# Wider clears between GpSimd's indirect transfers in a fused attention and mixture-of-experts layer

### Which function is being tuned?

```python
def _L0_ffn_ref(inputs, rw1, rb1, rw2, rb2, W1, b1, W2, b2):
    ...
    score = jax.nn.relu(xf @ rw1 + rb1) @ rw2 + rb2
    _, topi = jax.lax.top_k(score, TOP_K)
    mask = jnp.zeros(score.shape, bool).at[jnp.arange(T)[:, None], topi].set(True)
    gate = jax.nn.softmax(jnp.where(mask, score, -jnp.inf), axis=-1)
    out = jnp.zeros_like(xf)
    for e in range(N_EXPERTS):
        h = jax.nn.relu(xf @ W1[e] + b1[e])
        y = h @ W2[e] + b2[e]
        out = out + gate[:, e:e + 1] * y
...
x = x + ga * _L0_attn_ref(h, ...)
h = _layernorm(x, axis=-1) * (1 + cb) + sb
x = x + gb * _L0_ffn_ref(h, ...)
```

### What was edited?

The tile that is cleared grows from 240 to 440 columns of 128 rows. In the first three parts of the dispatch a clear still covers 240 columns; from the fourth part on (the parts count from 0, so `p` is 3) and in all of the scatters it covers 440.

```diff
-            unread = sm("unread", [P, 240])
+            unread = sm("unread", [P, 440])
...
+            NARROW, WIDE, WIDE_FROM = 240, 440, 3
...
-                def breath():
+                def breath(columns):
 
                     if breaths[0]:
                         e.wait_ge(p_br, breaths[0])
-                    e.memset(unread[:, :], 0.0).then_inc(p_br, 1)
+                    e.memset(unread[:, 0:columns], 0.0).then_inc(p_br, 1)
                     breaths[0] += 1
...
                         dispatch(e, r // 2, r % 2)
-                        breath()
+                        breath(NARROW if p < WIDE_FROM else WIDE)
                         if p == len(PARTS) - 1 and r % 2 == 1:
                             scatter(sent)
-                            breath()
+                            breath(WIDE)
                             sent += 1
                 for j in range(sent, NF):
                     scatter(j)
                     if j < NF - 8:
-                        breath()
+                        breath(WIDE)
```

### What did one profiled run look like?

The page is one execution under the profiler, slowest core; times in us unless marked ns, Lnnn a source line. Parts: engine busy times, 40 slices in busy tenths (PEclk is TensorE's granted clock), DMA queues, the critical chain, the costliest instruction groups (busy, mean ns, idle before and its releaser), DMA issues.

```text
span 500.5 us, 16706 instructions
## 1 busy us (share of the span) xinstructions
PE 428.9 (86%) x5299; PEld 339.9 (68%) x5299; DVE 367.7 (73%) x1026; ACT 348.6 (70%) x1521; POOL 371.4 (74%) x586
## 2 busy tenths in 40 slices
PE   6998888898888888888889997859899999998336
PEld 5565666666666666666655444859799999998236
DVE  6767999999999999999956665646855555546504
ACT  3677999999999999999966562515487776648100
POOL 6984855555678667886743888888988888888830
PEclk9999999999999999999989997979999999999859
DMA  8561000000000130030060122133332323217137
GB/s 219 123 184 49 14 12 12 13 11 14 13 13 13 24 108 13 12 93 13 9 196 12 48 68 76 49 106 98 105 95 72 95 83 89 80 56 241 49 119 218
DMA packets 61519, 36.54 MB, mean 73 GB/s; under 512 B 25806, under 2 KB 57334, under 8 KB 61306
## 3 DMA queue, kind: packets, MB, share of 16 engines
q1 hardware_dynamic: 55834, 25.83, 19.6%
q0 software_dynamic: 4352, 9.45, 5.5%
q10 hardware_dynamic: 1248, 0.20, 0.2%
HBM read 20.56 MB, written 14.88 MB: 71 GB/s over the span
## 4 chain that ended last, share of the span: by engine, by line
PE 36%; ACT 22%; DVE 19%; issue 12%; POOL 8%; DVEq 2%; DMA 0%; POOLq 0%; ACTq 0%
ACT pr L1034 22%; PE pAm L1958 10%; DVE nmax L1101 8%; PE pAm L1495 5%; PE pSpm L1966 4%; POOL y_scr L1670 4%; PE pScm L1966 4%; DVE oT L947 2%; PE pSpm L1502 1%; DVEq L1570 1%; POOL unread L1679 1%; PE pm L767 1%; PE pV L761 1%; PE pScm L1265 1%; PE pQ L754 1%
## 5 line engine op out<-in xcount | busy, mean ns | idle before, releaser
L1034 ACT ACTIVATE pr<-pS,nmax 128x136 f32<-128x136 f32 x512 | 184.9, 380 | 13.5 <-DVE nmax L1101 13.2
L1725 ACT ACTIVATE act<-pAm,w1t 128x128 f32<-128x128 f32 x288 | 82.7, 378 | 52.6 <-PE pAm L1958 52.6
L1034 ACT ACTIVATION_READ_ACCUMULATOR pr<-pS,nmax 128x1 f32 x512 | 108.6, 212 | 0.0
L1063 PE MATMUL pS<-kT,qbd 64*128 64x136 f32 x1024 | 93.8, 302 | 1.5 <-ACT pr L1034 1.2
L1958 PE MATMUL pAm<-hgT,w1t 128*128 128x128 f32 x576 | 80.4, 285 | 11.7 <-DVE w1t L1818 8.9
L1101 DVE TENSOR_REDUCE nmax<-pS 128x4 f32<-128x544 f32 x128 | 87.6, 684 | 2.1 <-PE pS L1067 1.4
L1109 DVE STREAM_TRANSPOSE prT<-pr 128x640 f32<-128x640 f32 x96 | 81.1, 845 | 8.7 <-ACT pr L1034 0.2
L1670 POOL DMA_INDIRECT y_scr<-ys,si x72 | 73.8, 1025 | 12.9 <-issue 11.4
L1958 PEld LDWEIGHTS pAm<-hgT,w1t 128*128 128x128 f32 x576 | 73.5, 200 | 13.2 <-DVE w1t L1818 10.1
L1063 PEld LDWEIGHTS pS<-kT,qbd 64*128 64x128 f32 x1024 | 68.3, 186 | 14.5 <-ACT pr L1034 1.1
L1635 POOL DMA_INDIRECT xs<-h_all,pos_i x64 | 65.8, 1028 | 11.2 <-issue 9.8
(11 more groups left out here) (304 smaller groups left out, 715.5 us busy)
## 6 DMA issues: line engine op xcount, KB each, us to landing
hg<-xs SPq DMA_DIRECT2D x72, 72.0 KB, 1.9
vbd<-v_scr SPq DMA_DIRECT2D x132, 16.0 KB, 1.8
v_scr<-h_all SPq DMA_DIRECT2D x8, 256.0 KB, 2.5
h_all<-y_scr SPq DMA_DIRECT2D x8, 256.0 KB, 4.8
w_all<-y_scr SPq DMA_DIRECT2D x8, 256.0 KB, 4.7
x_all<-in_L_attn_x SPq DMA_DIRECT2D x3, 512.0 KB, 6.3
w_all<-in_L_ffn_W SPq DMA_DIRECT2D x2, 768.0 KB, 5.0
w_all<-in_L_ffn_W SPq DMA_DIRECT2D x3, 512.0 KB, 5.5
```

Source lines behind the costliest of these rows:

```text
L1034: e.activation(pr[:, n, to:to + SPAN], scored(j, gi)[:, lo:lo + SPAN], ACT.Exp, bias=nmax[:, k:k + 1], scale=-1.0, accum_out=rs[u][:, k:k ...
L1063: e.matmul(scored(j, gi)[:, n * BANK + f * SPAN:n * BANK + (f + 1) * SPAN], qbd[j % RING][of_head, 2 * gi + f, :], kT[of_head, first:first ...
L1725: e.activation(ac(u)[:, k, :], pU[u % W][:, k, :], ACT.Relu, bias=w1t[u // 2 % 4][:, u % 2, FF + D + k:FF + D + k + 1]).then_inc(a_up.sem, 1)
```

### How fast was the old version?

| | us |
|---|---|
| median of 3 runs (lowest to highest) | 502.19 (501.34 to 502.51) |
| the profiled execution, its own time | 502.21 |
| its span in the profile | 500.5 |
| TensorE busy | 428.9 (86%) |
| GpSimd busy | 371.4 (74%) |
| VectorE busy | 367.7 (73%) |
| ScalarE busy | 348.6 (70%) |

### What happened to the run time?

Change in run time: +3.9%.

| | before | after |
|---|---|---|
| median, us (lowest to highest) | 501.96 (500.9 to 502.64) | 521.25 (519.68 to 523.5) |
| span of the profiled execution, us | 500.5 | 520.9 |
| ratio after / before, with its 95% interval | | 1.0386 (1.0364 to 1.0409) |

The kernel is slower by 19.3 us, 3.9%. The two profiled executions took 502.21 and 522.83 us, so their spans differ by a little more, 20.4 us.

What follows compares the result with a forecast made beforehand. GpSimd's unbroken sequence of transfers and clears was taken to bound the kernel up to the last scatter. 502.2 us plus 17 us for 96 clears longer by 0.18 us gave 519 us, range 514.5 to 522.5 us.

Steps and rivals of the forecast that it cites:

- GpSimd sets the end, without slack: From the fourth dispatch part to the last scatter, GpSimd's unbroken sequence sets the pace and cannot absorb a longer clear.
- 96 clears of 0.18 us, 17 us: Dispatch parts four and five and remaining scatters: 200 more columns add 0.18 us to each of 96 clears, 17 us.
- The price of a column: GpSimd's clears: 0.89 ns per column, from clears of 160 and 448 columns taking 222 and 479 ns.
- Longer gaps could only spare VectorE's copies some disturbance: VectorE's copies beside GpSimd's chain: longer gaps might disturb them less, but those copies don't set the end; no gain counted.
- a little contention saved: Whole kernel: a little less contention, or a column priced a little lower, would bring 515 us instead of 519 us.
- The experts are far enough ahead, so late result buffers cost nothing: TensorE's experts lead the scatters by 15.1 us, so later dispatches and later returned result buffers should cost nothing more.
- The other side: GpSimd's transfers may hide queue waits that longer clears overlap; transfers shorten, time stays at 502 us; chance of same 0.02.

### Why was the prediction right?

**GpSimd sets the end, without slack: right, and this is the main cause.** The forecast was that a longer clear is paid in full because GpSimd never waits between the fourth dispatch part and the last scatter. The idle time before the scatters is 12.9 us before and after, all of it gaps of 0.16 to 0.31 us; the stretch from the fourth part's first dispatch to the last scatter grew by 19.85 us, from 158.60 to 178.45 us, and the kernel by 19.3 us. With only the 40 clears of the dispatch loop wide the kernel took 509.8 us, with only the 56 behind the remaining scatters wide 512.35 us, against 502.2 us with none; the two losses, 1.6% and 2.1%, add up to the 3.86% of the whole change within its interval. With 40 columns in place of 240 in the same 96 clears it took 487.43 us. The length of the clears is shown to be the cause in both directions.

**96 clears of 0.18 us, 17 us: the term was a little small, and two errors in it offset each other.** It measured 18.2 us in the clears and 1.3 us in the transfers. The price of a column was taken from two clears of other tiles (222 ns at 160 columns, 479 ns at 448). An undisturbed clear of the chain grew from 0.313 us to 0.480 us (medians), 0.167 us and not 0.178 us: 96 x 0.167 = 16.0 us. What remains of the 18.2 us, 2.2 us, is disturbance, which the forecast left out. So the price was too high by 1 us and the disturbance was missing; that 17 us came so near is partly luck. In the kernel before 15 of the 96 clears were prolonged, to 0.55 us in the mean; in the changed kernel 27 were, to 0.70 us, and every one of them in either kernel overlaps a copy of VectorE that fetches the weights (`w1t`). Length alone doesn't set how many are: with 40 columns 22 of the 96 were prolonged, to 0.37 us in the mean, again each in such an overlap. Of the transfers longer than 1.0 us, 36 of 38 before and 31 of 38 after overlap a copy too, so their 1.3 us may be the same disturbance. VectorE pays as well: its 72 copies took 542 ns in the mean before and 594 ns after. Four instructions of the changed kernel show it from both sides (start, duration, engine):

```profile
448.24 0.48 POOL L1680 MEMSET unread<- 128x440 f32 x1
448.33 0.74 DVE L1819 COPY w1t<-w_all 128x644 f32 x1 [0.89 <-DVE ys L1835]
...
451.62 0.50 DVE L1819 COPY w1t<-w_all 128x644 f32 x1 [0.39 <-DVE ys L1835]
451.75 0.77 POOL L1680 MEMSET unread<- 128x440 f32 x1
```

In the first pair the clear began first, kept its 0.48 us, and the copy took 0.74 us; in the second the copy began first, kept its 0.50 us, and the clear took 0.77 us. There are 39 such overlaps of a clear and a copy in the changed kernel. The clear began first in 11, and took 0.48 to 0.49 us in all of them. The copy began first in 28, each time while the transfer ahead of the clear still ran: in three it kept its 0.50 us and the clear took 0.73 to 0.77 us, in 24 both were prolonged, the clear to 0.69 or 0.70 us.

The Trainium skill, "SBUF — State Buffer", section "Who interferes with whom", says that a VectorE copy in a two-port mode and a GpSimd instruction exclude each other, and that the one that starts first holds the shared ports to its end. These pairs agree as to which of the two keeps its time; the other lost less than the whole overlap, 0.24 us of 0.39 us in the first pair and 0.29 us of 0.37 us in the second. The profile does not show in which mode the copies ran. That the overlap is the cause of the 2.2 us is read from the trace; no run took the copies away.

**Longer gaps could only spare VectorE's copies some disturbance, and a little contention saved might bring 515 us: wrong in sign.** The copies took longer with the longer clears between the transfers, 594 against 542 ns in the mean. As far as the traces show, it reaches the end only by what it adds to GpSimd's own instructions, the 2.2 us above and perhaps the transfers' 1.3 us.

**The experts are far enough ahead, so late result buffers cost nothing: right in the time, though the stalls came.** ScalarE waited 15.7 us for the first half of the tokens, not 5.3 us, and TensorE stood 11.3 us behind it; VectorE also waited 4.8 us for a result buffer to come free. With the weighting of the first half moved behind the experts their last result came 17 us earlier, TensorE waited 33.7 us for the last scatter instead of 18.3 us, and the kernel took 521.23 us against 521.25 us. The margin held because the same clears that delayed the experts delayed the last scatter more: the experts' last result came 18.2 us later, at 483.4 us, and the last scatter 21.5 us later, at 502.3 us.

**The other side, that transfers hide a wait for a queue which a longer clear would overlap: didn't occur.** The scatters took 1.025 us in the mean before and 1.040 us after; they did not shorten.

### What carries over to other kernels?

Where an engine's timeline shows the same short gap between all of its instructions and the last engine of the chain waits for it, a filler instruction is work on the critical path: count the instances and multiply by the undisturbed difference, taken from the same instruction where it can be. Leave room for collisions with other engines, which added 2.2 us to 16.0 us here and whose number did not simply follow the length. Long new waits on other engines say nothing by themselves; move one out of the way and see whether the final wait takes up the gain, as it took 15.4 us of 17 us here. The price holds in the other direction only until the next engine sets the end: at 40 columns GpSimd spent 16.1 us less in its stretch, and already waited 7.1 us for results.

### What did the runs show of the hardware?

The undisturbed clears of the chain took 0.146 us at 40 columns, 0.313 us at 240 and 0.480 us at 440 (medians): 0.167 us for 200 columns more, both times. Clears that a copy of VectorE prolonged took 0.359, 0.532 and 0.692 us (medians): 0.21 to 0.22 us more at each length. So what counts is how many collide, 22, 15 and 27 of 96, and not how long each is. Between two indirect transfers the smallest is nearly free. In the last eight scatters, which have no clear between them, the gap is 0.30 us; with a clear it is the clear and 0.16 or 0.17 us more. From the start of one transfer to the start of the next it took 1.28 us with a clear of 40 columns (437.85 to 439.13 us in the run with 40 columns), and 1.27 us with none, as at the end of the changed kernel:

```profile
501.05 0.97 POOL L1671 DMA_INDIRECT y_scr<-ys,si  x1 [0.30 <-issue]
502.32 0.97 POOL L1671 DMA_INDIRECT y_scr<-ys,si  x1 [0.30 <-issue]
```
